# Sparse attention: convolution over time by band matrices on TensorE, and three smaller rearrangements

### Which function is being tuned?

```python
# delta memory: keys of 8 numbers are scaled to length 1 before the scan over time
k_norm = k_t / (jnp.linalg.norm(k_t, axis=-1, keepdims=True) + 1e-06)
retrieved = jnp.einsum('bnij,bnj->bni', S, k_norm)
S_new = jnp.tanh(S + jnp.einsum('bni,bnj->bnij', v_t - retrieved, k_norm))
out = Sq * jax.nn.silu(Sq)          # Sq = S_new applied to q_t

# sparse attention: q, k, v are convolved over time with 4 taps each
def _dendritic(x, kernel):
    w = kernel.shape[0]
    s = x.shape[1]
    padded = jnp.pad(x, ((0, 0), (w - 1, 0), (0, 0)))
    out = kernel[0] * padded[:, 0:s]
    for i in range(1, w):
        out = out + kernel[i] * padded[:, i:i + s]
    return out

# output of every attention: softmax weights times values, then a projection
out = jnp.einsum('bhqk,bhkd->bhqd', probs, v)
out = out.transpose(0, 2, 1, 3).reshape(b, s, d)
return out @ proj_w.T + proj_b
```

### What does the change do?

Four edits are made together. In the convolution stage, TensorE multiplies each tile of rows by a band matrix that holds the taps of q, k and v side by side (3 x 128 columns) instead of the identity, with a second small matmul for the three time steps that reach into the previous tile; ScalarE copies 384 columns per tile and half into a double-buffered result. VectorE builds the bands once. In the output projection the inverted sums stay on chip as 64 rows, and TensorE copies each to 16 partitions by a matmul with a matrix of ones and zeros; the products use four PSUM buffers in place of eight. In the delta memory the norms are taken in groups of four tiles inside the loop over tiles, and the last products and sums run on four tiles at a time.

The delta memory (root in ScalarE's loop, the rest in VectorE's; then the end of the recurrence):

```diff
+                    if j == 1 and i >= 1:
+                        roots(i - 1)
...
-            act.wait_ge(ss_full, 1)
-            nc.scalar.activation(norm[:], norm[:], ACT.Sqrt).then_inc(root_full, 1)
+            roots(NG - 1)
...
+
+            def unit_keys(k):
+                group = norm[:, k * UN * NBK:(k + 1) * UN * NBK]
+                dve.wait_ge(root_full, k + 1)
+                nc.vector.tensor_scalar(group, group, 1e-6, None, ALU.add)
+                dve.drain()
+                nc.vector.reciprocal(group, group)
+                dve.drain()
+                dve.wait_ge(pj_used, ONE + 1 + (k + 1) * UN)
+                keys = kvq[:, k * UN:(k + 1) * UN, 0, :].rearrange("p t (n e) -> p t n e", e=BK)
+                inverse = group.rearrange("p (t n a) -> p t n a", n=NBK, a=1).to_broadcast([P, UN, NBK, BK])
+                nc.vector.tensor_tensor(keys, keys, inverse, ALU.mult)
...
-            dve.drain().then_inc(ss_full, 1)
-            dve.wait_ge(root_full, 1)
-            nc.vector.tensor_scalar(norm[:], norm[:], 1e-6, None, ALU.add)
-            dve.drain()
-            nc.vector.reciprocal(norm[:], norm[:])
-            dve.drain()
-            for t in range(NT):
-                k = kvq[:, t, 0, :].rearrange("p (n e) -> p n e", e=BK)
-                r = norm[:, t * NBK:(t + 1) * NBK].rearrange("p (n a) -> p n a", a=1).to_broadcast([P, NBK, BK])
-                nc.vector.tensor_tensor(k, k, r, ALU.mult)
+                dve.drain().then_inc(ss_full, 1)
+                if i >= 1:
+                    unit_keys(i - 1)
+            unit_keys(NG - 1)
...
-            for t in range(NT):
-                nc.scalar.activation(kvq[:, t, 2, :], kvq[:, t, 1, :], ACT.Silu).then_inc(silu_done, 1)
+            for t in range(0, NT, GROUP):
+                nc.scalar.activation(kvq[:, t:t + GROUP, 2, :], kvq[:, t:t + GROUP, 1, :], ACT.Silu).then_inc(silu_done, 1)
...
-            for t in range(NT):
-                dve.wait_ge(silu_done, t + 1)
-                nc.vector.tensor_tensor(kvq[:, t, 0, :], kvq[:, t, 1, :], kvq[:, t, 2, :], ALU.mult)
+            for t in range(0, NT, GROUP):
+                tiles = slice(t, t + GROUP)
+                dve.wait_ge(silu_done, t // GROUP + 1)
+                nc.vector.tensor_tensor(kvq[:, tiles, 0, :], kvq[:, tiles, 1, :], kvq[:, tiles, 2, :], ALU.mult)
             dve.drain()
-            for t in range(NT):
-                nc.vector.tensor_tensor(core.x[:, t, :], core.x[:, t, :], kvq[:, t, 0, :], ALU.add)
+            for t in range(0, NT, GROUP):
+                tiles = slice(t, t + GROUP)
+                nc.vector.tensor_tensor(core.x[:, tiles, :], core.x[:, tiles, :], kvq[:, tiles, 0, :], ALU.add)
```

The convolution stage:

```diff
-        PAD = 3
+        REACH = 3
...
-        xt = st.sb("xt", [P, DC, PAD + S])
-        conv = st.sb("conv", [P, 3, DC, S])
+        shifts = st.sb("shifts", [P, P + 2 * REACH])
+        band = st.sb("band", [P, 3, P + REACH])
+        conv = st.sb("conv", [P, 2, 3, DC, S])
...
-            def transposes(b):
+            def columns_of(b):
                 if b >= 2:
                     pe.wait_ge(val_free, (b - 1) * HT)
                 for t in range(TB):
-                    n = t // 2
-                    if t % 2 == 0 and n >= 2:
-                        pe.wait_ge(tr_free, b * HT + n - 1)
                     pe.wait_ge(row_full, b * TB + t + 1)
                     for c in range(DC):
-                        k0 = (c * 2 + t % 2) * P
-                        last = nc.tensor.transpose(tp[:, n % 2, k0:k0 + P], xrow[:, t, c * P:(c + 1) * P], core.ident[:])
-                    if t % 2:
+                        m = t * DC + c
+                        if m >= 2:
+                            pe.wait_ge(tr_free, b * HC + m - 1)
+                        to = tp[:, m % 2, 0:3 * P].rearrange("p (i t) -> p i t", i=3)
+                        last = nc.tensor.matmul(to, xrow[:, t, c * P:(c + 1) * P], band[:, :, 0:P], start=True, stop=(t == 0))
+                        if t:
+                            last = nc.tensor.matmul(to[:, :, 0:REACH], xrow[:, t - 1, c * P:(c + 1) * P],
+                                                    band[:, :, P:P + REACH], start=False, stop=True)
                         last.then_inc(tr_full, 1)
...
             def project(b, n):
                 c, which = cw(n)
                 if n < 2:
-                    pe.wait_ge(conv_full, b * 3 + which + 1)
+                    pe.wait_ge(tr_free, (b + 1) * HC)
...
-            transposes(0)
+            pe.wait_ge(band_full, 1)
+            columns_of(0)
+            pe.wait_ge(w_in, 16)
+            project(0, 0)
+            project(0, 1)
             pe.wait_ge(small_in, 16 * len(loads))
...
             for b in range(B):
-                project(b, 0)
-                project(b, 1)
+                if b:
+                    project(b, 0)
+                    project(b, 1)
                 swapped(b, 0)
                 project(b, 2)
                 swapped(b, 1)
                 if b + 1 < B:
-                    transposes(b + 1)
+                    columns_of(b + 1)
                 project(b, 3)
                 swapped(b, 2)
                 swapped(b, 3)
...
             def columns(b):
-                if b:
-                    act.wait_ge(conv_full, b * 3)
-                for n in range(HT):
-                    act.wait_ge(tr_full, b * HT + n + 1)
-                    nc.scalar.activation(xt[:, :, PAD + n * 2 * P:PAD + (n + 1) * 2 * P],
-                                         tp[:, n % 2, :].rearrange("p (c t) -> p c t", c=DC), ACT.Copy).then_inc(tr_free, 1)
-                act.drain()
-
-            def first_tap(b, i):
-                if b and i < 2:
-                    act.wait_ge(sc_full, b * N)
-                if b and i == 2:
-                    act.wait_ge(val_full, b * HT)
-                nc.scalar.activation(conv[:, i], xt[:, :, 0:S], ACT.Identity, scale=taps[:, i, 0:1]).then_inc(tap_full, 1)
+                for t in range(TB):
+                    for c in range(DC):
+                        m = t * DC + c
+                        act.wait_ge(tr_full, b * HC + m + 1)
...
-                if b + 1 < B:
-                    first_tap(b + 1, 0)
                 second(b, 3)
-                if b + 1 < B:
-                    first_tap(b + 1, 1)
                 copy_values(b)
-                if b + 1 < B:
-                    first_tap(b + 1, 2)
...
+            nc.gpsimd.memset(shifts[:], 0.0)
+            pool.drain()
+            nc.gpsimd.affine_select(out=shifts[:], in_=shifts[:], compare_op=ALU.not_equal, fill=1.0, base=-REACH,
+                                    pattern=[[1, P + 2 * REACH]], channel_multiplier=-1).then_inc(shifts_set, 1)
...
-            def convolve(b, i):
-                dve.wait_ge(tap_full, b * 3 + i + 1)
-                for j in range(1, 4):
-                    for c in range(DC):
-                        nc.vector.scalar_tensor_tensor(out=conv[:, i, c, :], in0=xt[:, c, j:j + S],
-                                                       scalar=taps[:, i, j:j + 1], in1=conv[:, i, c, :],
-                                                       op0=ALU.mult, op1=ALU.add)
+            def bands():
+                dve.wait_ge(taps_in, 3 * 16)
+                dve.wait_ge(shifts_set, 1)
+                for back in range(REACH + 1):
+                    shifted = shifts[:, REACH - back:REACH - back + P + REACH]
+                    for i in range(3):
+                        tap = taps[:, i, REACH - back:REACH - back + 1]
+                        if back == 0:
+                            last = nc.vector.tensor_scalar(band[:, i, :], shifted, tap, None, ALU.mult)
+                        else:
+                            last = nc.vector.scalar_tensor_tensor(out=band[:, i, :], in0=shifted, scalar=tap,
+                                                                  in1=band[:, i, :], op0=ALU.mult, op1=ALU.add)
                     last = dve.drain()
-                last.then_inc(conv_full, 1)
+                last.then_inc(band_full, 1)
 
...
-            nc.vector.memset(xt[:, :, 0:PAD], 0.0).then_inc(pad_set, 1)
             statistics(0)
+            bands()
             layer_rows(0)
...
             for b in range(B):
-                convolve(b, 0)
                 if b:
                     third(b - 1, 3)
-                convolve(b, 1)
-                convolve(b, 2)
                 by_cosine(b, 0)
                 by_cosine(b, 1)
                 by_sine(b, 0)
```

The output projection:

```diff
-        inverse = st.sb("inverse", [P, B, DC, S])
-        sums = st.sb("sums", [P, B, P])
+        sums = st.sb("sums", [NHEADS, S])
+        heads = st.sb("heads", [NHEADS, NHEADS, HD])
...
-        y = st.ps("y", [P, 8, 512])
...
+        y = st.ps("y", [P, 4, 512])
+        inverse = st.ps("inverse", [P, DC, 2, 512])
...
+            sp.dma_start(sums[:], sum_dram[:, :]).then_inc(sums_in, 16)
             for b in range(B):
```

(133 more changed lines are left out.)

22 lines of the change are left out of this document (9 added, 13 removed).

### Where does the old version spend its time?

How to read it: one execution, slowest core, us unless ns; L and a number is a source line. 1 busy time by engine, 2 the same in 40 slices (tenths; PEclk the granted TensorE clock), 3 DMA queues, 4 the chain that set the end, 5 groups by cost and what they waited for, 6 DMA issues and landing times. The chain is left out here.

```text
span 6683.5 us, 116265 instructions
## 1 busy us (share of the span) xinstructions
PE 5189.7 (78%) x33128; PEld 2961.2 (44%) x33129; DVE 4409.3 (66%) x10077; ACT 3569.9 (53%) x6862; POOL 1684.0 (25%) x5172
## 2 busy tenths in 40 slices
PE   7996678977998779979564666667666665799978
PEld 4684565843443434436332333333333333344456
DVE  5434795346776678841585888888888885788631
ACT  2132222212656246633236999999999993266622
POOL 0303002030000000000004676666676671000000
PEclk9898897988999889989786877777777777899989
DMA  2231002335443454520021111111111112635320
GB/s 91 92 112 51 0 0 73 118 99 129 74 73 62 146 95 79 82 73 1 12 94 59 34 34 36 32 35 35 32 35 35 32 29 69 164 62 84 52 64 26
DMA packets 322231, 418.59 MB, mean 63 GB/s; under 512 B 61665, under 2 KB 208994, under 8 KB 321570
## 3 DMA queue, kind: packets, MB, share of 16 engines
q1 hardware_dynamic: 309282, 377.45, 23.9%
q0 software_dynamic: 12288, 33.57, 1.6%
HBM read 257.57 MB, written 152.04 MB: 61 GB/s over the span
## 5 line engine op out<-in xcount | busy, mean ns | idle before, releaser
L2505 ACT ACTIVATE attn_b_heads_signs<-attn_b_heads_scores,attn_b_heads_at_now 128x256 bf16<-128x256 f32 (+6 forms) x1792 | 1465.1, 819 | 67.5 <-POOLq L2646 29.6
L2017 ACT ACTIVATE ffn_heads_pt<-ffn_heads_sct 128x1024 f32<-128x1024 f32 (+3 forms) x768 | 588.7, 811 | 347.8 <-PE ffn_heads_sct L1948 266.7
L2397 PE MATMUL attn_b_heads_sc<-attn_b_heads_ka,attn_b_heads_qa 96*128 96x512 bf16 (+3 forms) x768 | 319.5, 499 | 472.1 <-DVE attn_b_heads_scores L2684 366.8
L2070 DVE TENSOR_REDUCE ffn_heads_nmax<-ffn_heads_sc 128x1 f32<-128x512 f32 (+1 forms) x896 | 582.7, 687 | 117.8 <-PE ffn_heads_sc L1922 67.5
L1919 PE MATMUL ffn_heads_sc<-ffn_heads_ks,ffn_heads_qs 96*128 96x512 bf16 (+3 forms) x1536 | 484.7, 344 | 71.8 <-DMA ffn_heads_v<-v_rows 62.9
L2739 DVE MAX8 attn_b_heads_below<-attn_b_heads_sc 128x8 f32<-128x256 f32 (+6 forms) x448 | 371.4, 834 | 120.2 <-issue 85.9
L2684 DVE TENSOR_SCALAR_CACHE_REDUCE attn_b_heads_scores<-attn_b_heads_sc 128x128 f32<-128x128 f32 (+7 forms) x512 | 373.4, 757 | 89.9 <-PE attn_b_heads_sc L2400 75.9
L1944 PE MATMUL ffn_heads_sct<-ffn_heads_qs,ffn_heads_ks 99*128 99x512 bf16 (+3 forms) x1536 | 408.7, 328 | 6.2 <-DMA ffn_heads_qs<-ffn_heads_mrow 3.5
L2017 ACT ACTIVATE attn_a_heads_pt<-attn_a_heads_sct 128x1024 f32<-128x1024 f32 (+3 forms) x384 | 295.8, 811 | 189.6 <-PE attn_a_heads_sct L1948 147.1
L2716 DVE TENSOR_SCALAR_CACHE_REDUCE attn_b_heads_above<-attn_b_heads_scores,attn_b_heads_below 128x256 bf16<-128x256 f32 (+6 forms) x448 | 363.1, 872 | 41.3 <-POOL attn_b_heads_below L2623 41.3
L2523 ACT ACTIVATE attn_b_heads_pt<-attn_b_heads_sct 128x512 f32<-128x512 f32 x576 | 335.6, 593 | 82.8 <-PE attn_b_heads_sct L2451 81.3
(11 more groups left out here) (441 smaller groups left out, 12166.1 us busy)
## 6 DMA issues: line engine op xcount, KB each, us to landing
qk<-ffn_qkv_part SPq DMA_DIRECT2D x96, 256.0 KB, 2.5
ffn_heads_qs<-qk SPq DMA_DIRECT2D x192, 128.0 KB, 4.5
ffn_heads_ks<-qk SPq DMA_DIRECT2D x192, 128.0 KB, 7.1
ffn_xs<-rows_sorted SPq DMA_DIRECT2D x36, 512.0 KB, 4.2
products_sorted<-ffn_y SPq DMA_DIRECT2D x36, 512.0 KB, 3.2
v_rows<-ffn_qkv_vt SPq DMA_DIRECT2D x8, 2048.0 KB, 8.3
ffn_heads_v<-v_rows SPq DMA_DIRECT2D x32, 512.0 KB, 8.8
qk<-attn_a_qkv_part SPq DMA_DIRECT2D x48, 256.0 KB
```

The costliest lines, as they stand in the source:

```text
L2017: nc.scalar.activation(pt[:, j % PT, 2 * p:2 * p + 2, 0:nb * P], sct[:, p, :, 0:nb * P], ACT.Exp).then_inc(pt_full, 1)
L2070: last = nc.vector.tensor_reduce(flat[:, first:second + 1:step], sc[:, bank, 0:len(fill) * w].rearrange("p (n k) -> p n k", k=w), AX.X, AL ...
L2397: last = nc.tensor.matmul(sc[:, n % 2, lo:hi], q[:, t * P:(t + 1) * P], k[:, lo:hi], start=True, stop=not has and not more)
L2505: last = nc.scalar.activation(signs[:, OFF[t] - P:OFF[t + 1] - P], scores[:, h % 4, OFF[t]:OFF[t + 1]], ACT.Sign, bias=at_now[:, h % 4, 0, ...
```

### How fast was the old version?

| what | value |
|---|---|
| time before, median of 3 | 6692.36 us |
| the profiled execution's own time | 6685.28 us |
| span of the profiled execution | 6683.5 us |
| busy: TensorE, VectorE, ScalarE | 5189.7, 4409.3, 3569.9 us |
| convolution stage, first instruction of VectorE to last store | 3235.52 to 3539.4 us |
| VectorE's taps in it (72 instructions) | 89.2 us |
| ScalarE's first taps in it (12 instructions) | 23.9 us |
| output projection of attention a, first load to the next stage's first instruction | 2158.22 to 2227.17 us |
| granted TensorE clock in that output projection (1 is full) | 0.75 |
| GB/s moved in it | 135 |
| one reciprocal of 128 x 128 sums there | 0.89 us |

### Did it help?

Change in run time: -0.45%.

The change makes the kernel faster by half a per cent: 6660.8 us, the median of 5 runs (6658.82 to 6664.5), against 6693.87 us before (5 runs, 6686.64 to 6699.06). The ratio is 0.9955, with a 95% interval of 0.9943 to 0.9966. The forecast was 6604 us with a range that ended at 6640 us.

The account below looks back on a forecast made before the run. Stages run one after the other, with the output projection bound by the broadcast of inverted sums. Projection 52 us, convolution 33, delta norms nothing and recurrence ends 3 sum to 88 us saved: 6604 us, range 6565 to 6640 us.

Parts of the forecast that it names:

- Output projection: Four output projections: dropping the broadcast of inverted sums ends each stage 13 us earlier, 52 us in all.
- 13 us of loads and reciprocals: Output projection: loads and two reciprocals of 512 elements (together about 6.6 us) take some 13 us of the stage.
- 43 us of TensorE's work: Output projection: four batches, each 7.17 us for the product and about 3.5 us for spreading sums, at a mixed clock.
- VectorE's wait of 10.76 us: Output projection before the change: VectorE waits 10.76 us for the broadcast before a batch, TensorE 3.74 us more.
- Convolution: Convolution stage: taps, 22.98 us a batch, leave VectorE; 33 us expected from the first batch and the shorter period together.
- The first batch: Convolution stage: its taps all lay on the path, so it gains about 15 us net of building the bands.
- the turn: Convolution stage: TensorE's turn into columns grows from about 4 to about 16 us a batch.
- the period: Convolution stage: time per batch falls from 62.2 us only to some 57 us.
- Norms in the delta loop: Delta memory: the tail of reciprocal and 32 products moves into the loop, ahead of the next group's rows; nothing is won.
- the price of 2.4 us a group: Delta memory loop: VectorE's steps ahead of the next group's rows cost about 2.4 us on the path, seven times.
- The recurrence's ends: Delta memory: the wider ends of the recurrence give about 3 us.

### Why was the prediction wrong: right in direction, little over a third of the size?

The measured gain is 33 us, where 88 were forecast. The main cause of what was gained is the output projection: with it alone the kernel took 6665.22 instead of 6691.92 us, 26.7 us less, and its four stages are 30 us shorter in the changed kernel. The convolution stage adds 18 us, 12.5 of them in its first batch. Against that stand 10 us of the delta loop and 21.5 us in two softmax heads stages that nobody touched. By the traces, 67 of the 88 us are missing: 22 in the projection, 15 in the convolution, 10 in the delta loop, 2 in the recurrence and 21.5 in the heads stages, less 3 us that other stages gave. Point by point:

- **Output projection, forecast 52 us, measured 30.** The mechanism was right: the reload of inverted sums bounded the stage, and TensorE bounds it now. The forecast added up 13 us of loads and reciprocals and 43 us of TensorE's work. The mis-sized term is TensorE's work, 43 us at "a mixed clock". The 43 us are four times 7.17 us for the product and 3.6 us for spreading the sums over the partitions; both are rows at the full clock, so no slow stretch was in them. From the first spreading product to its end TensorE's work took 52.7 us in attention a (from 2172.16 to 2210.80 + 14.08 in the trace): the granted clock was 0.50 after 11.78 us of waiting, and it stayed there up to 2191.20. A run with 18 products of the identity put ahead of each projection's work shows what the clock is worth: in attention b it was 1.00 when the spreading came, the same 14 records took 6.27 instead of 12.31 us, and the stage took 52.8 instead of 61.6 us. The other term, 13 us of loads and reciprocals, was too long: the first product began 7.0 us into the stage, as it needs half of the inverted sums only. VectorE's wait of 10.76 us and TensorE's of 3.74 us before a batch were read as one on top of the other; they overlap, but the sum did not use them. One of the four stages also gained less because it had been shorter before (65.7 against 69.0 us).
- **Convolution, forecast 33 us, measured 18.** The first batch gave 12.5 us, where 15 were forecast, and the other three 2.1 us each, where the period was to fall by 5 (15 and three times 5.2 make 30.6, not 33). VectorE lost the taps' 22.98 us a batch, but it waits 20 to 23 us more. About 11 us of that are the turn: it lasts 20.5 us, not 16, with 3.6 us of waiting for ScalarE's first copies, and VectorE waits 19.4 us in it, against 8.3 to 8.6 us before. The rest is a wait that the forecast left out, and this is the step that failed: the projections of the next batch ran beside the taps before, and with the taps gone VectorE waits 6.9 to 10.1 us for the first of them and 2.2 us for the second. Leaving out the small products alone shortened each batch by 3.2 us and the stage by 9.3 us, which shows that TensorE's turn is on the path. ScalarE does not set its pace: it waits 0.38 us for TensorE before most of the 16 copies.
- **Norms in the delta loop, forecast no change, measured 10 us slower.** That the norms stand ahead of the next rows on the path was seen; the price of 2.4 us a group was not enough. The period rose from 13.4 to 17.6 us: TensorE waits 2.7 us longer (4.19 instead of 1.50 us), close to that price, and the eight records after that wait take 4.30 instead of 2.85 us, at a granted clock of 0.67 instead of 1.00. The slower records are the term that was left out. With the norms put back after the loop the stage took 133.3 us, with them in the loop 145.6 us, and with the norms in the loop but behind the rows 120.5 us. The order inside VectorE's list, with one more group of delay, is the whole difference of 25 us.
- **The recurrence's ends, forecast 3 us.** That stage and the experts after it together lost 0.9 us.
- **What was not in the sum at all: 21.5 us in untouched stages.** The change puts more instructions into TensorE's list (ahead of the last heads stage its trace has 28089 weight loads instead of 27817) and so moves the loops that come later. In the last heads stage 42 packets of instructions are now read instead of 15, with a wait of TensorE at each return of its loop and a slower clock after it: 558.9 instead of 541.4 us. With 18 tiny products, which do hardly any work, added ahead of each output projection, both heads stages fell to 542.7 us with 15 packets and the kernel to 6640.4 us. The rival, that filler work or the clock shortened these stages, falls with that run. The Trainium skill, page "Runtime: NRT & Kernel Launch", section "Instruction fetch mechanics", says that an engine holds only a window of its instructions, fetched in blocks of 16 KiB, and that a taken branch to a target outside the window stalls until it is fetched. The trace agrees: 42 packets are 0.69 MB, 16.4 KB each, and the waits come once a return. The first heads stage is another case: it read 42 packets before the change too. It took 550.3 us in both traces with the old output projection and 553.3 to 554.3 us in the four with the new one and no added products, so the 4.0 us come with the new projection; that they too are a matter of place is likely, as the tiny products took this stage to 542.7 us, but a run for it alone is missing.

The same shift blurs totals. The convolution alone made the kernel only 4.7 us faster, within the noise, although its stage was 18.8 us shorter; with the norms put back the total did not move, although its stage was 12.3 us shorter. Here stage lengths from the trace, each from one execution, were the better evidence. Left open: why the sparse attention's heads stage took 2071.9 instead of 2058.0 us in the run with the norms put back, and why one broadcast load came later in the run with the convolution alone, whose output projection took 71.0 instead of 65.7 us there without a change to it.

### What carries over to other kernels?

Moving work from a busy engine to another pays only where the new work does not stand in the same chain: here the taps' 23 us on VectorE became 20 to 23 us of waits of VectorE, for TensorE's longer turn and for projections that the taps had hidden. Work that is folded into a loop belongs behind the instruction that the next turn waits for, not ahead of it; that order alone was worth 25 us here. And when a stage that was not touched changes its length, look at the instruction queue: a longer program before a loop cost 17.5 us here, over half of what the whole change won.

### What did the runs show of the hardware that was not expected?

- A loop on TensorE whose code did not change took 541 to 543 us with 15 instruction packets and 549 to 559 us with 42, over the last heads stage of eight programs, by nothing but its place in the list as far as the runs tell.
- 14 short products ahead of the work raised the granted clock in all four projections, but in three of them it was 0.50 again over the next products (attention a: 0.87 from 2171 to 2174 us, 0.50 from 2178 to 2191 us, its stage 1.5 us longer). In one it stayed at 1.00, and that stage was 8.8 us shorter. A filler is no sure way to the higher clock.
- A low granted clock outlasted the wait before it: in the changed kernel's first output projection it was 0.50 over 12.20 us in which TensorE was busy without a gap, and 1.00 only later.
- One reciprocal over 128 partitions by 1024 elements took 6.55 us, and two over 64 partitions by 512 took 6.56 us together, though they hold half the elements: the cost follows the elements in a partition.
